# Layer 1 permutes six columns per round and takes its own product along; layers 2 and 3 move which tiles bring their values with them

## The chip, the cores and the metric

The kernel runs on one core of one Trainium2 chip. The metric is the device time of one execution in microseconds; with several executions it is their median. TensorE is written PE, VectorE DVE, ScalarE ACT, GpSimd POOL and SyncE SP; `PEq` or `DVEq` is an engine's sequencer.

## The reference

Four graph layers follow each other on N = 3125 nodes of 256 features and E = 53125 edges sorted by their end `dst`. Each layer adds its result to x after a normalization and a relu:

```
h = max(layernorm(x), 0)
L0: x += mean over heads of attention weights between the two ends of one edge
L1: x += h @ W1.T + b1 + mean_over_edges(h[nbr]) @ W2.T + b2
L2: x += layernorm(Wo(softmax over the edges of a node of Q[dst].(K[src] + 0.2 rel)) * V[src]) ...)
L3: hid = max([f[row], f[col], elem] @ A1 + ab1, 0); w = exp(leaky(hid @ A2 + ab2) - max)
    x += segment_sum(w * f[col]) / segment_sum(w)     with f = relu(h @ W1 + b1) @ W2 + b2, 4 heads
```

Layers 1 and 3 sum edges by `src` (edge_index[0]) and fetch rows of `dst`; layer 2 sums by `dst` and fetches rows of `src`. So edges are needed in two orders.

## The kernel before

**Edges.** Nodes are split into 25 buckets of 125. In either order the edges lie in tiles of 128 that belong to one bucket each: 440 tiles, two to a unit (UT = 2), 220 units, four units to a round (RING = 4), 55 rounds (NIT). Every edge stage is a ring over four buffers. POOL's program is written out without a loop and issues one indirect DMA for each tile, a gather of 128 rows; the other engines loop over rounds. All waits are on semaphores that count units or tiles.

**The front** (0 to 818 us) finds for every edge its place in both orders. The records of the first order are scattered to HBM by 416 indirect DMAs on POOL, one for each column of 128 edges. Of the second order's 416 columns, 196 (EC - PERM) are scattered the same way by `scatter_records` (L243 to L251), 60 of them (DST_L1) at the end of layer 1 and 136 at the start of layer 2. The other 220 (PERM = NU) are put in order by matmuls.

**Layer 1** (`layer_1`, L855) gathers rows of h (L185), DVE makes a 0/1 matrix of each tile (L241) and PE sums the tile's rows by node (L923), after which DVE adds the sums to the bucket's accumulator (L280). In each unit one column of the second order rides along: DVE flags its lanes (L957), ACT makes three scaled copies (L910) and the flags of its tile from a square and a relu over 448 columns (L906, L912), and PE adds three 128x448 matmuls to one PSUM bank (L927). DVE begins each round with eight register loads of the buckets' numbers (L263). After the loop come two dense products over 25 node blocks: h times W1 (own, fill at L976) and the mean times W2 (fill at L981). Both use `turn_and_multiply` (L193) on PE and `feed_products` (L220) on DVE, in groups of five blocks. Between them the whole accumulator is scaled by the inverse counts (L978 to L980). Meanwhile POOL scatters its 60 columns in groups of four; a group waits for the landing of the group before the last.

**Layer 2, keys** (`layer_2_scores`, L1000). DVE normalizes x, and a dense stage with three products for each block makes q, k and v (L1167), which SP stores group by group as the table `tab_kv` (L1057, L1058). DVE then adds two biases to h and x (L1172, L1173), clears v where a node has edges (L1178), waits for the second order's records, which SP reads back once POOL's last scatter has landed (L1060), and unpacks them (L1185 to L1197); only then can POOL gather. In units 0 to 2 of a round the gather brings key and value together (2 KB for each edge), and SP spills the values to `v_edges` (L1065); the buffer may be gathered into again when its spill has landed. In unit 3 (ALONE) it brings the key alone. DVE adds and multiplies (L1220, L1225) on what PE computed (L1142, L1145).

**Layer 2, values** (`layer_2_values`, L1369). Units 0 to 2 are read back by SP (256 KB each), unit 3 is gathered from the table (L1407). DVE weighs one tile of a unit (L1462), ACT the other (L1419), PE sums (L1434), DVE adds two units later (L280).

**Layer 3.** `layer_3_scores` (L1726) gathers 516-word rows of `tab_dst`, or in unit 3 (BOTH) 774-word rows of `tab_both` that hold the features as well; SP spills those features to `feats_edges` (L1757). DVE adds (L1846) and takes relu and product (L1852). `layer_3_pool` (L1863) is built like layer 2's values: units 0 to 2 are gathered (L1915), unit 3 is read back (L1894).

## Time and profile before

| | us |
|---|---|
| median of 3 runs (lowest, highest) | 4214.99 (4213.78, 4218.62) |
| the profiled execution's own time | 4218.32 |
| its span | 4216.5 |
| busy PE, DVE, ACT, POOL | 2711.3, 2998.1, 2115.8, 2527.6 |
| DMA queue of POOL, of SP | 358.62 MB, 154.31 MB |

Busy times are sums over stages that differ; a stage is read by its own window of the span. "Idle before, from X" names what ended an engine's idle time; "issue" means that nothing visible did. A gather's row on POOL shows the making of its descriptors, not the transfer.

### The profile page before, as it was taken

The numbers are of one execution on the slowest core, as the hardware profiler recorded it, in microseconds if no ns is written. First come the engines' busy times: TensorE is split into PE (matmuls) and PEld (weight loads), VectorE is DVE, ScalarE is ACT, GpSimd is POOL, SyncE is SP. The second block draws the span as 40 slices with busy tenths as digits, with TensorE's granted clock in tenths as the row PEclk, the third lists the DMA queues.
The fourth block names the chain that finished last, engine by engine and source line by source line (L and its number), as shares of the span: only waits on it lengthen the run. The fifth ranks groups of instructions, "written<-read, shape, count | busy, mean of one in ns | idle before, by whom it ended". The sixth has DMA issues, their size and how long they took to land. (4 is left out here: it accounts for less than half of the span.)

```text
span 4216.5 us, 77358 instructions
## 1 busy us (share of the span) xinstructions
PE 2711.3 (64%) x12873; PEld 1845.2 (44%) x12874; DVE 2998.1 (71%) x8443; ACT 2115.8 (50%) x9848; POOL 2527.6 (60%) x2434
## 2 busy tenths in 40 slices
PE   0310566476666760999997577678857777756664
PEld 0210344233333550666665344455645655634442
DVE  6886444455555663888887888854369999987776
ACT  2000344377777100555554566512259999965553
POOL 1787777477777777666775222200057777757774
PEclk9955555599999985999999899988989999988887
DMA  1111100133333120787886455401267877854444
GB/s 69 32 14 20 32 2 2 45 104 105 105 105 105 20 61 26 230 240 233 242 242 183 119 151 156 124 20 62 62 184 228 231 230 230 229 132 139 139 139 112
DMA packets 259026, 516.73 MB, mean 123 GB/s; under 512 B 66947, under 2 KB 152170, under 8 KB 257965
## 3 DMA queue, kind: packets, MB, share of 16 engines
q0 software_dynamic: 137824, 358.62, 31.3%
q1 hardware_dynamic: 120970, 154.31, 11.6%
q10 hardware_dynamic: 170, 3.20, 0.2%
q14 instruction: 50, 0.40, 0.0%
q8 instruction: 12, 0.20, 0.0%
HBM read 422.88 MB, written 92.99 MB: 122 GB/s over the span
## 5 line engine op out<-in xcount | busy, mean ns | idle before, releaser
L250 POOL DMA_INDIRECT rec_src<-front_src_sorted,front_src_place x416 | 466.9, 1122 | 208.7 <-issue 128.8
L1790 ACT ACTIVATE l3b_hid<-l3b_hid 128x129 f32<-128x129 f32 x1760 | 519.9, 297 | 37.7 <-DVE l3b_hid L1852 33.1
L1815 PE MATMUL l3b_ps<-l_hid_src,l3b_sel_turned 126*128 x1760 | 442.4, 393 | 142.3 <-DVE l3b_hid L1846 142.1
L185 POOL DMA_INDIRECT l_rows<-tab_h,edge_others x440 | 416.6, 947 | 188.3 <-issue 131.3
L1771 POOL DMA_INDIRECT l3b_rows<-tab_dst,edge_others x330 | 372.3, 1128 | 129.0 <-issue 54.8
L1815 PEld LDWEIGHTS l3b_ps<-l_hid_src,l3b_sel_turned 126*128 126x128 f32 x1760 | 316.9, 190 | 231.0 <-issue 193.3
L1090 POOL DMA_INDIRECT l2a_rows<-tab_kv,edge_others x330 | 313.0, 949 | 163.8 <-issue 99.4
L1946 PE MATMUL l3c_ps<-l3c_weighted,l3c_sel 128*125 128x260 f32 x880 | 282.9, 465 | 171.8 <-DVE l3c_sel L241 75.9
L1915 POOL DMA_INDIRECT l3c_rows<-tab_both,l_feats_at x330 | 319.4, 968 | 101.4 <-issue 74.4
L923 PE MATMUL l_ps<-l_rows,l_sel 128*125 128x257 f32 x880 | 249.7, 407 | 172.3 <-DMA l_rows<-tab_h,edge_others 136.6
L1434 PE MATMUL l2c_ps<-l2c_weighted,l2c_sel 128*125 128x260 f32 x880 | 263.1, 429 | 120.8 <-DVE l_v L280 96.5
L1111 ACT ACTIVATE l2a_keys<-l2a_keys 128x64 f32<-128x64 f32 x880 | 213.8, 244 | 252.8 <-DVE l2a_keys L1225 252.8
L1790 ACT ACTIVATION_READ_ACCUMULATOR l3b_hid<-l3b_hid (+1 forms) x1760 | 329.0, 187 | 0.0
L1931 ACT ACTIVATE l3c_weighted<-l3c_rows,l_score 128x64 f32<-128x64 f32 x880 | 233.5, 336 | 177.1 <-DMA l3c_rows<-tab_both,l_feats_at 176.3
L1407 POOL DMA_INDIRECT l2c_rows<-tab_kv,dst_pieces x110 | 106.9, 971 | 320.9 <-DVE l2c_weighted L1462 134.0
L1946 PEld LDWEIGHTS l3c_ps<-l3c_weighted,l3c_sel 128*125 128x125 f32 x880 | 177.6, 221 | 276.7 <-DVE l3c_acc L280 208.1
L1419 ACT ACTIVATE l2c_weighted<-l2c_rows,l_score 128x64 f32<-128x64 f32 x880 | 233.4, 336 | 129.6 <-DMA l2c_rows<-tab_kv,dst_pieces 105.2
L910 ACT ACTIVATE l_lane_pieces<-l_lane_flags,dst_pieces 128x128 f16<-128x128 f16 x660 | 214.3, 387 | 151.5 <-DVE l_lane_flags L957 151.5
L1852 DVE SCALAR_TENSOR_TENSOR l3b_hid<-l3b_hid,l3b_a 128x516 f32<-128x516 f32 x440 | 283.4, 682 | 0.0
L280 DVE TENSOR_TENSOR l_acc<-l_acc,l_ps 125x257 f32 x440 | 185.5, 421 | 137.5 <-PE l_ps L923 103.8
L923 PEld LDWEIGHTS l_ps<-l_rows,l_sel 128*125 128x125 f32 x880 | 153.0, 192 | 271.9 <-DVE l_acc L280 117.0
L1142 PE MATMUL l2a_ps<-l2a_rel_wide,l2a_k 64*128 64x256 f32 x880 | 249.6, 404 | 29.6 <-DVE l2a_keys L1225 28.6
(364 smaller groups left out, 7475.6 us busy)
## 6 DMA issues: line engine op xcount, KB each, us to landing
v_edges<-l2a_rows SPq DMA_DIRECT2D x165, 256.0 KB
l2c_rows<-v_edges SPq DMA_DIRECT2D x165, 256.0 KB
feats_edges<-l3b_rows_both SPq DMA_DIRECT2D x55, 256.0 KB
l3c_rows<-feats_edges SPq DMA_DIRECT2D x55, 256.0 KB
tab_both<-l3a_both_out SPq DMA_DIRECT2D x5, 1889.6 KB
l_rows<-tab_h,edge_others POOLq DMA_INDIRECT x440, 2.7
rec_src<-front_src_sorted,front_src_place POOLq DMA_INDIRECT x416
tab_dst<-l3a_both_out POOLq DMA_DIRECT2D x5, 1259.8 KB, 25.5
```

What stands on the lines that cost most here:

```text
L185: pool.indirect_dma_start(rows(k, j), None, table, bass.IndirectOffsetOnAxis(ap=index[:, tile:tile + 1], axis=0)).then_inc(got[k], 16)
L250: pool.indirect_dma_start(rec, bass.IndirectOffsetOnAxis(ap=place[:, k:k + 1], axis=0), records[:, k, :], None).then_inc(group_done[n % 2] ...
L923: last = pe.matmul(ps_sum[:, k % 2 * UT + j, 0:D + 1], sel[:, k, j, 0:NR], rows[:, k, j, :], start=True, stop=True)
L1090: pool.indirect_dma_start(rows[:, k, j, :], None, b["tab_kv"], bass.IndirectOffsetOnAxis(ap=c["other"][:, 1, tile:tile + 1], axis=0)).then ...
L1142: pe.matmul(ps[:, 4 + k % 2, j * D:(j + 1) * D], sel_turned[0:REL, k, j, 128:256], rel_wide[:].rearrange("r h d -> r (h d)"), start=True, ...
L1434: last = pe.matmul(ps[0:NR, k * UT + j, 0:D + H], sel[:, k, j, 0:NR], weighted[:, k, j, :], start=True, stop=True)
L1771: pool.indirect_dma_start(rows_both[:, j, :] if k == BOTH else rows_own[:, k, j, :], None, b["tab_both"] if k == BOTH else b["tab_dst"], b ...
L1790: last = act.activation(units, units, ACT.Copy, accum_out=score[:, bass.ds((i * RING + k) * UT + j, 1), hd])
L1815: last = pe.matmul(ps[:, 2 + 2 * j + half, 0:HA // 2], sel_turned[0:NR + 1, k, j, :], hid_src[:, bass.ds(buckets[k * UT + j], 1), half * ( ...
L1852: dve.scalar_tensor_tensor(hid[:, k, j, :], hid[:, k, j, :], 0.0, a2[:], ALU.max, ALU.mult).then_inc(weighted, 1)
L1915: pool.indirect_dma_start(rows[:, k, j, :], None, b["tab_both"].rearrange("n (k w) -> (n k) w", w=FW), bass.IndirectOffsetOnAxis(ap=b["fea ...
L1946: last = pe.matmul(ps[0:NR, k * UT + j, 0:D + H], sel[:, k, j, 0:NR], weighted[:, k, j, :], start=True, stop=True)
```

## The change

It has six parts.

1. Layer 1 orders six columns in a round instead of four. Column five: DVE makes its lane flags and tile flags, ACT the three scaled copies. Column six: DVE makes all of it. PE adds six matmuls for the two. PERM becomes 330, so 86 columns are left to scatter: 26 in layer 1 (two groups of 13) and 60 in layer 2.
2. Layer 1's own product runs in rounds 5 to 54, one block in two rounds; PE, DVE and the loop body are written out twice for it.
3. The scaling by the inverse counts moves into the fill of the remaining dense stage.
4. Layer 2's two bias additions move into the dense stage, before the take of v.
5. Layer 2's values are joined in units 0 and 2 only; units 1 and 3 gather the key alone and later the value alone.
6. Layer 3's features ride along in three tiles of eight: both tiles of unit 3 and the second of unit 1.

```diff
-PERM = NU
-DST_L1 = 15 * GROUP_DST
+PERM_IT = RING + 2
+PERM = NIT * PERM_IT
+GROUP_L1 = 13
+DST_L1 = 2 * GROUP_L1
+JOINED = range(0, RING, 2)
+BOTH = {(RING - 1, 0): 0, (RING - 1, 1): 1, (1, 1): 2}
...
@@ layer_1, POOL
-            scatter_records(pool, c["dst_place"], c["dst_sorted"], rec_dst, 0, DST_L1, 0, group_done, GROUP_DST)
+            scatter_records(pool, c["dst_place"], c["dst_sorted"], rec_dst, 0, DST_L1, 0, group_done, GROUP_L1)
@@ ACT, after the four units of a round
+                act.wait_ge(fifth_flagged, at(i, 1, 1))
+                wait_for(act, fifth_permuted, at(i, 1, 0))
+                for p in range(3):
+                    last = act.activation(lane_pieces[:, RING, p, :], lane_flags[:, RING, :], ACT.Copy, ...
@@ PE
+                    if half == 0 and k == 1:
+                        turn_own(n)
+                    if half == 1 and k == 1:
+                        multiply_own(n)
...
+                pe.wait_ge(fifth_ready, at(i, 1, 1))
+                for p in range(3):
+                    last = pe.matmul(ps_perm, lane_pieces[:, RING, p, :], tile_flags[:, RING, :], start=False, ...
+                pe.wait_ge(sixth_ready, at(i, 1, 1))
+                for p in range(3):
+                    last = pe.matmul(ps_perm, lane_pieces[:, RING + 1, p, :], tile_flags[:, RING + 1, :], ...
@@ DVE
+            def flag_fifth(i):
+                wait_for(dve, fifth_permuted, at(i, 1, 0))
+                dve.tensor_scalar(tile_flags[:, RING, :], iota[:], c["dst_tile"][:, column], 0.0, ALU.add, ALU.is_equal)
+                dve.tensor_scalar(lane_flags[:, RING, :], iota[:, 0:128], c["dst_lane"][:, column], None, ALU.is_equal)
+            def make_sixth(i):
+                wait_for(dve, sixth_permuted, at(i, 1, 0))
+                dve.tensor_scalar(tile_flags[:, RING + 1, :], iota[:], c["dst_tile"][:, column], 0.0, ALU.add, ALU.is_equal)
+                for p in range(3):
+                    last = dve.tensor_scalar(lane_pieces[:, RING + 1, p, :], iota[:, 0:128], c["dst_lane"][:, column],
+                                             c["dst_pieces"][:, p, column], ALU.is_equal, ALU.mult)
...
                 for k in range(RING):
                     flag_lanes(i, k)
+                    if k == 2:
+                        flag_fifth(i)
+                    if k == 1:
+                        make_sixth(i)
+                    if half == 0 and k == 0:
+                        fill_own(n)
+                    if half == 0 and k == 3:
+                        take_own(n)
+                    if half == 1 and k == 3:
+                        add_own(n)
                     select(i, k, 2)
...
-            feed_products(dve, lambda b, slot: dve.tensor_copy(slot, h[:, b, :]), add_to_x, ..., own)
-            step(dve.tensor_tensor(acc[:, :, 0:D], acc[:, :, 0:D], wide(total), ALU.mult))
-            feed_products(dve, lambda b, slot: dve.tensor_copy(slot, acc[:, b, 0:D]), add_to_x, ..., dense)
+            feed_products(dve, lambda b, slot: dve.tensor_scalar(slot, acc[:, bass.ds(b, 1), 0:D]..., total[:, bass.ds(b, 1)], None, ALU.mult), ...
@@ layer_2_scores, DVE
+            dve.wait_ge(ends_loaded, 32)
+            def take_product(n, m, product):
+                if m == 2:
+                    dve.tensor_tensor(x[:, n, :], x[:, n, :], bias[:, 5, :], ALU.add)
+                    dve.tensor_tensor(h[:, n, :], h[:, n, :], bias[:, 4, :], ALU.add)
+                return dve.tensor_tensor(nodes[m][:, n, 0:D], product, bias[:, m, :], ALU.add)
...
-            for n in range(NB):
-                dve.tensor_tensor(h[:, n, :], h[:, n, :], bias[:, 4, :], ALU.add)
-                last = dve.tensor_tensor(x[:, n, :], x[:, n, :], bias[:, 5, :], ALU.add)
@@ layer_2_scores, SP; POOL and layer_2_values follow
-                for k in range(ALONE):
+                for k in JOINED:
@@ layer_2_values, POOL
-            for u in range(ALONE, NU, RING):
+            for u in range(1, NU, 2):
@@ layer_3_scores, SP
-                sp.wait_ge(got[BOTH], at(i, 16 * UT, 16 * UT))
-                sp.dma_start(b["feats_edges"][:, bass.ds(i * UT, UT), :], rows_both[:, :, HA:HA + D]).then_inc(spilled, 16)
+                for k in (1, RING - 1):
+                    sp.wait_ge(got[k], at(i, 16 * UT, 16 * UT))
+                    sp.dma_start(b["feats_edges"][...], rows_both[:, mine[0]:mine[-1] + 1, HA:HA + D]).then_inc(spilled[k], 16)
@@ layer_3_pool, POOL
-                if k == BOTH:
+                if (k, 0) in BOTH:
                     continue
...
                 for j in range(UT):
+                    if (k, j) in BOTH:
+                        continue
```

## Rows read from the trace of the kernel before

**Rows 1.** Windows by stage: length, busy us PE, PEld, DVE, ACT, POOL, clock, DMA.

```profile
824.00:1397.00 573.00, 384.90 (x1540) 212.18 (x1540) 323.67 (x1103) 424.09 (x1099) 423.31 (x447) 0.96 0.38 105
1397.00:1437.00 40.00, 29.00 (x150) 23.32 (x150) 29.83 (x80) 0.00 (x0) 31.05 (x30) 0.97 0.03 2
...
1486.00:1590.00 104.00, 76.70 (x350) 63.55 (x350) 67.51 (x160) 0.22 (x1) 79.12 (x70) 0.87 0.20 55
1590.00:1616.00 26.00, 0.00 (x0) 0.00 (x0) 25.42 (x78) 0.00 (x0) 20.94 (x14) 0.53 0.18 51
1616.00:1688.00 72.00, 0.00 (x0) 0.00 (x0) 4.59 (x8) 0.00 (x0) 46.54 (x49) 0.50 0.06 14
1688.00:2299.00 611.00, 573.46 (x2648) 411.45 (x2648) 512.02 (x1557) 342.82 (x1974) 417.62 (x440) 0.99 0.80 236
...
2347.00:2727.00 380.00, 263.12 (x880) 158.62 (x880) 317.56 (x1102) 247.72 (x1100) 106.86 (x110) 0.94 0.54 153
...
3088.00:3733.00 645.00, 492.00 (x2204) 379.50 (x2204) 637.01 (x1551) 597.31 (x3742) 497.81 (x440) 0.99 0.79 226
...
3751.00:4184.00 433.00, 282.93 (x880) 177.57 (x880) 329.23 (x1106) 249.56 (x1101) 319.41 (x330) 0.87 0.49 134
```

**Rows 2.** Line 185 on POOL, layer 1 (ns min/median/max, first, last start).

```profile
L185 POOL DMA_INDIRECT l_rows<-tab_h,edge_others x440: 942/946/1027, 824.0 to 1387.0; - x147
```

**Rows 3.** DVE's rounds in layer 1; a wait, 900:1380 (us, times, longest).

```profile
1101.51 0.29 DVE L957 TENSOR_SCALAR l_lane_flags<-iota,dst_lane 128x128 f16<-128x128 f32 x1 [2.07 <-issue]
...
1111.67 0.28 DVE L957 TENSOR_SCALAR l_lane_flags<-iota,dst_lane 128x128 f16<-128x128 f32 x1 [2.06 <-issue]
...
DVE l_acc L280 <- PE l_ps L923: 69.1, 95, 2.6
```

**Rows 4.** Single DVE lines: ns min/median/max, first and last start.

```profile
L1204 DVE TENSOR_SCALAR l2a_k<-iota,edge_records x446: 267/279/500, 1689.9 to 2296.3; 128x125 f32<-128x125 f32 x149
...
L1205 DVE TENSOR_SCALAR l2a_k<-iota,edge_records x446: 233/246/468, 1690.1 to 2296.5; 128x64 f32<-128x64 f32 x149
...
L752 DVE TENSOR_SCALAR front_arena<-x_nodes,front_stats x25: 395/400/442, 415.5 to 423.3; 125x256 f32<-125x256 f32 x25
...
L1178 DVE TENSOR_SCALAR l_v<-l_v,l2a_empty x25: 332/353/544, 1607.2 to 1614.6; 125x256 f32<-125x256 f32 x25
```

**Rows 5.** In order of time, 1488 to 1689 us: start, us, engine line.

```profile
1488.70 6.82 DVE L143 TENSOR_TENSOR l_out<-x_nodes,l2a_stats 125x6400 f32<-125x6400 f32 x1
1488.96 7.39 POOL L250 DMA_INDIRECT rec_dst<-dst_sorted,dst_place  x1 [0.30 <-issue]
...
1684.62 0.94 DVE L1185 TENSOR_TENSOR edge_records<-edge_records,edge_others 128x448 f32<-128x448 f32 x1 [67.28 <-DMA edge_records<-rec_dst]
...
1688.85 1.17 POOL L1090 DMA_INDIRECT l2a_rows<-tab_kv,edge_others  x1 [10.29 <-DVE l2a_unpacked L1192]
```

**Rows 6.** Dense stage's end in layer 2; DMA rate, 1586:1610 in 40 slices.

```profile
1589.44 0.43 DVE L1167 TENSOR_TENSOR l_v<-l2a_ps,l2a_bias 125x256 f32 x1 [0.46 <-PE l2a_ps L216]
...
GB/s 14 4 0 4 0 4 0 8 94 79 108 119 97 117 112 121 108 109 102 117 120 119 110 117 118 119 121 39 0 0 0 0 0 0 0 0 0 17 0 4
```

**Rows 7.** Waits in layer 2's key stage, 1688:2299: us, times, longest.

```profile
POOL l2a_rows L1090 <- DMA v_edges<-l2a_rows: 47.4, 51, 2.9
...
DVE l2a_keys L1220 <- DMA l2a_rows<-tab_kv,edge_others: 23.7, 30, 1.5
```

**Rows 8.** POOL and DVE in layer 2's value stage.

```profile
2506.23 0.94 POOL L1407 DMA_INDIRECT l2c_rows<-tab_kv,dst_pieces  x1 [4.40 <-ACT l2c_weighted L1419]
...
2507.18 0.48 DVE L241 TENSOR_SCALAR l2c_sel<-iota,edge_records 128x125 f32<-128x125 f32 x2 [0.89 <-issue]
```

**Rows 9.** Layer 3's scores, 3088:3733: packets, MB, share of 16 DMA engines.

```profile
q0 software_dynamic: 35200, 130.80, 72.4%
q1 hardware_dynamic: 15104, 14.69, 6.6%
```

**Rows 10.** Line 1915 on POOL, layer 3's pooling.

```profile
L1915 POOL DMA_INDIRECT l3c_rows<-tab_both,l_feats_at x330: 940/946/2931, 3751.1 to 4170.7; - x165
```

More of the change, by code:

```diff
@@ L1037, in layer_2_scores @@
         got = [sem(f"got{k}") for k in range(RING)]
-        spilled = [sem(f"spilled{k}") for k in range(ALONE)]
+        spilled = {k: sem(f"spilled{k}") for k in JOINED}
         dst_loaded, v_stored, score_cleared, scored_1 = sem("dst_loaded"), sem("v_stored"), sem("score_cleared"), sem("scored_1")
@@ L1062, in spill @@
             def spill(i):
-                for k in range(ALONE):
+                for k in JOINED:
                     sp.wait_ge(got[k], at(i, 16 * UT, 16 * UT))
-                    sp.dma_start(b["v_edges"][:, bass.ds((i * RING + k) * UT, UT), :], rows[:, k, :, D:2 * D]).then_inc(spilled[k], 16)
+                    sp.dma_start(b["v_edges"][:, bass.ds((i * RING + k) * UT, UT), :], rows[:, k // 2, :, D:2 * D]).then_inc(spilled[k], 16)
             each_round(sp, NIT, spill)
-            for k in range(ALONE):
+            for k in JOINED:
                 sp.wait_ge(spilled[k], 16 * NIT)
@@ L1385, in unit_got @@
         def unit_got(eng, i, k):
[L1386 removed]
+            eng.wait_ge(got[k], at(i, 16 * UT, 16 * UT) if k not in JOINED else at(i, 16, 16))
         @block.sync
@@ L1392, in load @@
             def load(i):
-                for k in range(ALONE):
+                for k in JOINED:
                     wait_for(sp, weighted_ready, at(i, RING, k + 1 - RING))
@@ L1747, in layer_3_scores, with row_of @@
         got = [sem(f"got{k}") for k in range(RING)]
-        spilled = sem("spilled")
+        spilled = [sem(f"spilled{k}") for k in range(RING)]
         block = phase.ctx.enter_context(nc.Block())
+        own_slots = [(k, j) for k in range(RING) for j in range(UT) if (k, j) not in BOTH]
+        def row_of(k, j):
+            return rows_both[:, BOTH[k, j], :] if (k, j) in BOTH else rows_own[:, own_slots.index((k, j)), :]
         @block.sync
@@ L1881, in layer_3_pool @@
         got = [sem(f"got{k}") for k in range(RING)]
+        back = {k: sem(f"back{k}") for k, j in BOTH if j}
         block = phase.ctx.enter_context(nc.Block())
         def unit_got(eng, i, k):
-            eng.wait_ge(got[k], at(i, 16, 16) if k == BOTH else at(i, 16 * UT, 16 * UT))
+            alone = sum((k, j) not in BOTH for j in range(UT))
+            if alone:
+                eng.wait_ge(got[k], at(i, 16 * alone, 16 * alone))
+            if alone < UT:
+                eng.wait_ge(back[k], at(i, 16, 16))
         @block.sync
```

146 lines of the change are left out of this document (99 added, 47 removed).

## The prediction

> **What bounds the kernel now.** I read it stage by stage, since each stage has a bound of its own. The windows come first [rows 1]: POOL is busy 423 of 573 us in layer 1's edge loop, DVE 324, ACT 424, PE 385. But POOL's gathers are issued back to back, 440 of them from 824 to 1387 [rows 2], 1.28 us each; its row shows 0.95 us, so the rest is issue time and POOL is the bound. DVE has slack: 69.1 us of waits for PE in 480 us [rows 3]. After the loop, 40 us hold layer 1's own product and the scaling [rows 1]. Layer 2 begins with a dense stage (104 us), 26 us of bias and clearing work, and 72 us in which DVE does next to nothing while POOL finishes its scatters [rows 1]; the wait for the records that follow them is 67.28 us long, and the first gather starts at 1688.85 [rows 5]. The key stage is close to PE's limit, 573 of 611 us busy [rows 1], but POOL waits 47.4 us for spills and DVE 23.7 us for rows [rows 7]. Layer 2's values and layer 3's scores are DVE's: 318 of 380 with 0.89 us of unhidden loads at each round's start [rows 1, 8], and 637 of 645 [rows 1]. Layer 3's pooling does the same DVE work as layer 2's values (1106 and 1102 instructions, 329 and 318 us), yet takes 433 against 380 us [rows 1]: 330 gathers from 3751 to 4171 [rows 10] are 1.27 us each, and POOL is the bound.
>
> **Part by part.**
>
> *Layer 1's loop.* POOL's eight gathers make a round of 10.2 us: two rounds begin 10.16 us apart [rows 3] (the whole loop, with start and end, is 573/55 = 10.4). DVE has 1.44 us of waits in a round (69.1 us in 48 rounds) [rows 3], so 8.7 us of work, of which 2.07 are register loads. Added for columns five and six: two tile flags of 448 columns, one lane flag and three pieces of 128 columns. A `tensor_scalar` of 125 columns takes 279 ns, one of 64 columns 246 [rows 4]: 61 columns cost 33 ns, about two columns a clock tick, and the fixed part of a row is half covered by its neighbours. 448 columns so need about 0.36 us start to start, at half that rate 0.53; two-pointer forms are slower (400 against 353 ns for 256 columns, rows of L752 and L1178) [rows 4]. I take 0.45 for each tile flag and 0.22 for each of the four small ones: 1.8 us (bounds 1.5 and 2.1). The own product adds a fill, a take and an add for each two rounds; the window that holds it now shows 80 DVE instructions in 29.8 us [rows 1], 0.37 each: about 0.47 us a round with its waits (0.4 to 0.6). DVE's round is then 8.7 + 1.8 + 0.5 = 11.0 us. It passes POOL's 10.2, so DVE becomes the bound: 50 rounds x 0.82 = 41, four without own product x 0.3 = 1, less about 5 because the last gathers no longer end late: **+37 us** (bounds +18 and +65). ACT gets three copies more, 7.7 + 1.0 = 8.7 us a round, PE six matmuls at 0.25 (385 us for 1540) and half an own product, 7.0 + 1.5 + 0.7 = 9.2 [rows 1]; both stay under 11.0. In PE's queue the next unit's sums stand behind the wait for columns five and six, which ACT and DVE finish about a microsecond before they are wanted: nothing, as long as that holds (see the rival).
>
> The Trainium skill (SBUF — State Buffer, on the port pair shared by VectorE and GpSimd) says that a two-port VectorE operation shuts GpSimd's descriptor making out for its whole length, and this speaks against more DVE work beside gathers. This trace agrees where DVE works long: a scatter took 7.39 us beside a 6.82 us operation [rows 5]. In layer 1 gathers stay at a median of 946 ns beside short operations [rows 2], so I charge nothing here.
>
> *Layer 1's tail.* The 40 us of own product and scaling go; the copy of the order and the two small operations on counts stay (1 us), and 25 fills become pointer forms (+0.05 us each): **-38** (-40 to -35). POOL has 26 scatters of 1.27 us, 33 us, under the remaining dense stage.
>
> *Layer 2 up to its first gather.* POOL has 60 scatters instead of 136, 76 us, plus some 14 us if two long DVE operations block it as one did [rows 5], under the dense stage and what precedes it. So the DVE chain bounds. The dense stage ends at 1589.9 as before; PE is its bound (v's take waited 0.46 us) [rows 6], so the 50 additions (26 us of window, 78 instructions, so 16 us for 50) hide there but for about 1.3 us. What they covered until now shows: SP's last two stores run from 1590.8 to 1606.2 (the filled slices) [rows 6], and the clearing of v must wait for them. Then come 25 clearings at 0.3 (8 us), a memset and small things (2.3), and 4.2 us of unpacking to the gather [rows 5]: 1589.9 + 1.3 + 16.3 + 8 + 2.3 + 4.2 = 1622, against 1688.85: **-67** (-74 to -58).
>
> *Layer 2's keys.* One unit of four no longer spills: 250 KB less gathered and 256 KB less spilled a round, a fifth of the stage's bytes, which work at 0.80 of the DMA engines [rows 1]. The 47.4 and 23.7 us of waits [rows 7] shrink; PE's 573 us and a start of about 8 are the floor, 581. I take half of the way and a bit, **-20** (-36 to 0), since two units still wait for spills.
>
> *Layer 2's values.* POOL issues 220 gathers, 280 us of 380; it stood idle 4.40 us before each pair [rows 8], so unit 1's pair fits in between. **+1** (0 to +8).
>
> *Layer 3's scores.* POOL's count is the same. Gathered bytes rise by 7.3 MB, spilled ones by 7.2 MB, on 145.5 MB; the share of the DMA engines goes from 79% to about 86% [rows 9]. DVE is the bound, and rows land early enough now. In the key stage of layer 2 such a load (0.80) came with waits, so not nothing: **+8** (0 to +35).
>
> *Layer 3's pooling.* Five gathers a round instead of six: 275 x 1.27 = 350 us, under the 380 us that DVE took for the same work in layer 2. 380 + 3 for the reduction ahead + 4 because POOL keeps only 0.5 us of slack a round: 387 against 433, **-46** (-55 to -20). SP's read-back grows by one tile a round.
>
> *Sum.* 37 - 38 - 67 - 20 + 1 + 8 - 46 = -125. From the profiled execution's 4218.3 this gives 4093; that execution is 3.3 above the median of its runs, so 4090 as a median.
>
> **The rivals.**
>
> A. *Layer 1 stays POOL's.* If all six small operations run at the low bound and half of the 2.07 us of loads hides behind DVE's new backlog, DVE's round is no longer than 10.2: the loop costs 0 instead of +37, 4053. For it: only the queue's own waits expose the loads. Against: 11.0 is well above it.
>
> B. *POOL is slowed by a full DVE.* In layer 3's scores, where DVE hardly pauses, 440 gathers share the 637 us that it is busy [rows 1], 1.45 us each. The same pitch in layer 1 makes a round 11.6 and the loop 33 us longer than forecast: 4123. The page on SBUF named above gives this outcome, by its lock. Against: layer 3's operations are 516 columns with two inputs, layer 1's 128.
>
> C. *Layer 3's scores become the DMA engines'.* At 86% the landings come late each round; at the upper bound, 27 us over my term: 4117.
>
> D. *Pooling does not drop to DVE's time*, because DVE and ACT wait for rows that five gathers in 6.35 us still bring just in time: it stays near 420, 4123. This is also the case in which the change does not do what it says for its last part.
>
> E. *Slower than before.* The place is PE's queue at the end of each round of layer 1: the sums of the next unit stand behind columns five and six. If ACT, waiting for DVE's late flags, and PE, waiting for ACT, form one chain, the wait repeats 55 times. It must reach 2.3 us a round (a round of 13.3) to eat the other 125 us; beyond that the kernel is slower, 4244 at 2.8 us. PE's load of 9.2 us speaks against it.
>
> **How the numbers follow.** Forecast 0.58, A 0.13, B 0.09, C 0.08, D 0.09, E 0.03. A measurement of this kernel can tell about 0.2%, 8 us, from no change. A to D are all faster by more than that; so faster 0.95, same 0.02 (E near its turning point), slower 0.03. Most of the forecast's own spread comes from layer 1's loop (+18 to +65) and the pooling; the range 4035 to 4145 takes in A to D and the likelier bounds and leaves out the ends where several terms miss together.
>
> **What would show it.** In layer 1's window, a round of 11.0 us, POOL with pauses that DVE's chain ends, and no DVE wait for PE; 448-column rows of about 0.45 us. DVE's 67 us wait gone, replaced by some 16 us behind the stores of v, and the first gather about 67 us earlier in its layer. Pooling near 387 with DVE busy over 80%, layer 3's scores within 10 us. The forecast is wrong if layer 1's loop keeps its 573 us or passes 640, if the pooling stays above 410, or if the key stage does not fall.

## The result, and the profile after

The changed kernel takes **4042.4 us**, median of 4 runs (4037.2 to 4046.1), beside 4214.5 (4213.8 to 4218.6) for the kernel before on the same chip: a ratio of 0.9589, 95% interval 0.9572 to 0.9605, so 172 us less. The forecast was 4090 with a range of 4035 to 4145. The profiled execution took 4046.1 us, its span is 4044.3.

The windows of the changed kernel by stage, columns as in [rows 1]:

```profile
824.00:1412.00 588.00, 457.67 (x2015) 264.82 (x2016) 421.88 (x1509) 481.68 (x1264) 425.58 (x447) 0.97 0.37 103
1412.00:1452.00 40.00, 31.24 (x157) 23.66 (x154) 27.71 (x80) 0.00 (x0) 18.47 (x20) 1.00 0.02 1
1452.00:1564.00 112.00, 74.91 (x341) 62.26 (x342) 87.09 (x227) 0.22 (x1) 70.85 (x60) 0.85 0.21 61
1564.00:1595.00 31.00, 2.25 (x11) 1.62 (x9) 16.08 (x47) 0.00 (x0) 0.64 (x1) 0.57 0.21 71
1594.00:2172.00 578.00, 571.31 (x2648) 412.65 (x2648) 522.77 (x1555) 357.98 (x1975) 418.20 (x440) 0.98 0.68 200
2220.00:2590.00 370.00, 253.08 (x880) 150.64 (x880) 318.25 (x1105) 242.66 (x1100) 208.31 (x220) 0.98 0.53 157
2951.00:3599.00 648.00, 495.12 (x2204) 381.89 (x2204) 638.49 (x1551) 595.11 (x3727) 497.06 (x440) 0.99 0.82 247
3619.00:4004.00 385.00, 257.80 (x874) 158.17 (x875) 320.75 (x1102) 247.88 (x1101) 264.65 (x276) 0.94 0.54 150
```

Windows have round ends, so for the differences I cut each trace at the first start of a stage's first gather (for layer 2's begin, of its first weight load) and the last start of its last DVE operation:

| stage | before, us | after, us | difference | forecast |
|---|---|---|---|---|
| layer 1's edge loop | 573.0 | 587.9 | +14.9 | +37 |
| its tail, to layer 2's begin | 81.2 | 41.4 | -39.8 | -38 |
| layer 2 up to its first gather | 210.7 | 140.8 | -69.9 | -67 |
| layer 2's keys | 609.4 | 576.7 | -32.7 | -20 |
| layer 2's values | 379.3 | 368.2 | -11.1 | +1 |
| layer 3's scores | 639.8 | 647.3 | +7.5 | +8 |
| layer 3's pooling with its start | 453.6 | 408.1 | -45.5 | -46 |
| all else, with the ends | 1269.5 | 1273.9 | +4.4 | 0 |

The sum is -172 against -125. The five terms besides the loop, the keys and the values came out within 5 us; those three were 22, 13 and 12 us too dear.

**Layer 1's loop.** Four views of the changed kernel: line 190's gathers, the waits in 900:1380, three round starts on DVE, and the six new operations in order of time.

```profile
L190 POOL DMA_INDIRECT l_rows<-tab_h,edge_others x440: 940/946/1191, 824.3 to 1402.4; - x147
```

```profile
DVE l_lane_flags L1007 <- issue: 93.8, 46, 2.3
DVE l_acc L285 <- DVE l_acc L285: 3.0, 20, 0.2
```

```profile
1082.07 0.29 DVE L1007 TENSOR_SCALAR l_lane_flags<-iota,dst_lane 128x128 f16<-128x128 f32 x1 [2.26 <-issue]
...
1084.06 0.44 DVE L1023 TENSOR_SCALAR l_tile_flags<-iota,dst_tile 128x448 f16<-128x448 f32 x1
1084.42 0.85 DVE L1025 TENSOR_SCALAR l_lane_pieces<-iota,dst_lane,dst_pieces 128x128 f16<-128x128 f32 x3
1085.19 0.47 DVE L246 TENSOR_SCALAR l_sel<-iota,edge_records 128x125 f32<-128x125 f32 x2
...
1086.67 0.45 DVE L1013 TENSOR_SCALAR l_tile_flags<-iota,dst_tile 128x448 f16<-128x448 f32 x1
1087.04 0.35 DVE L1014 TENSOR_SCALAR l_lane_flags<-iota,dst_lane 128x128 f16<-128x128 f32 x1
1087.23 0.48 DVE L246 TENSOR_SCALAR l_sel<-iota,edge_records 128x125 f32<-128x125 f32 x2
...
1092.23 0.29 DVE L1007 TENSOR_SCALAR l_lane_flags<-iota,dst_lane 128x128 f16<-128x128 f32 x1 [1.81 <-issue]
...
1102.71 0.29 DVE L1007 TENSOR_SCALAR l_lane_flags<-iota,dst_lane 128x128 f16<-128x128 f32 x1 [2.27 <-issue]
```

DVE no longer waits for PE; the 69.1 us of [rows 3] are gone, and only the loads at the round's start stay ("issue"). Read start to start, the flag of 448 columns takes 0.36 us (its row shows 0.44), three pieces 0.77, the second flag 0.37 and its lane flag 0.19: 1.69 us a round. The busy times of these rows add up to 2.09; neighbours overlap. POOL's gathers keep their median of 946 ns.

**Between layer 1 and the keys.** In order of time, DVE and POOL where the first gather becomes ready, then the scatters' line:

```profile
1581.06 6.65 DVE L1269 TENSOR_SCALAR l_v<-l_v,l2a_empty 125x256 f32<-125x256 f32 x25 [13.26 <-DMA tab_kv<-l_v]
...
1590.13 0.95 DVE L1276 TENSOR_TENSOR edge_records<-edge_records,edge_others 128x448 f32<-128x448 f32 x1
```

```profile
1594.36 1.16 POOL L1179 DMA_INDIRECT l2a_rows<-tab_kv,edge_others  x1 [46.84 <-DVE l2a_unpacked L1283]
```

```profile
L255 POOL DMA_INDIRECT rec_dst<-dst_sorted,dst_place x86: 952/958/7389, 1403.7 to 1546.6; - x86
```

The last scatter starts at 1546.6, and nobody waits for the record any more, where DVE waited 67.28 us in [rows 5]. What is late next is the wait for the stores of v, 13.3 us.

**Keys and pooling.** The waits for spills in the key stage (47.4 us in [rows 7]), and the pooling's gathers, 275 where [rows 10] had 330:

```profile
POOL l2a_rows_alone L1176 <- DMA v_edges<-l2a_rows: 15.5, 51, 0.3
...
POOL l2a_rows L1179 <- DMA v_edges<-l2a_rows: 3.1, 4, 0.9
```

```profile
L2024 POOL DMA_INDIRECT l3c_rows<-tab_both,l_feats_at x275: 940/946/2929, 3620.1 to 3996.2; - x138
```

PE is busy 571 of 578 us in the keys: the floor. DVE's wait for rows there, 23.7 us in [rows 7], is no longer on the list.

### The profile page after: what moved, and what is told of

It reads as the page before. It is cut to its first block and busy times, and to the rows that moved or that the text cites. A ratio compares the mean times of both kernels' runs of the same rounds, so it can differ in the third digit from the quotient of the medians.

```text
span 4044.3 us, 79158 instructions
## 1 busy us (share of the span) xinstructions
PE 2723.1 (67%) x13203; PEld 1849.0 (46%) x13204; DVE 3068.5 (76%) x8772; ACT 2182.2 (54%) x10013; POOL 2457.1 (61%) x2379
## 5 line engine op out<-in xcount | busy, mean ns | idle before, releaser
L1871 POOL DMA_INDIRECT l3b_rows<-tab_dst,edge_others x275 | 318.8, 1159 | 118.7 <-issue 69.2
L2055 PE MATMUL l3c_ps<-l3c_weighted,l3c_sel 128*125 128x260 f32 x880 | 259.4, 429 | 149.5 <-ACT l3c_weighted L2036 84.7
L1499 POOL DMA_INDIRECT l2c_rows<-tab_kv,dst_pieces x220 | 208.3, 947 | 209.4 <-DVE l2c_weighted L1554 63.2
L1526 PE MATMUL l2c_ps<-l2c_weighted,l2c_sel 128*125 128x260 f32 x880 | 253.1, 413 | 119.4 <-DVE l_v L285 90.8
L2024 POOL DMA_INDIRECT l3c_rows<-tab_both,l_feats_at x275 | 264.3, 961 | 113.0 <-issue 57.1
L1179 POOL DMA_INDIRECT l2a_rows<-tab_kv,edge_others x220 | 209.2, 951 | 130.5 <-issue 62.5
L2055 PEld LDWEIGHTS l3c_ps<-l3c_weighted,l3c_sel 128*125 128x125 f32 x880 | 159.1, 200 | 249.6 <-DVE l3c_acc L285 184.3
L964 PE MATMUL l_ps<-l_rows,l_sel 128*125 128x257 f32 x880 | 233.9, 389 | 36.4 <-DMA l_rows<-tab_h,edge_others 35.1
L1526 PEld LDWEIGHTS l2c_ps<-l2c_weighted,l2c_sel 128*125 128x125 f32 x880 | 150.6, 191 | 221.7 <-DVE l_v L285 156.3
L1234 PE MATMUL l2a_ps<-l2a_q,l2a_k 125*128 x880 | 251.6, 409 | 0.0
```

Source lines behind the costliest of these rows:

```text
L1234: last = pe.matmul(ps[:, 2 + k % 2, j * D:(j + 1) * D], sel_turned[0:NR, k, j, 0:128], q[:, bass.ds(buckets[k * UT + j], 1), :].rearrange( ...
L1526: last = pe.matmul(ps[0:NR, k * UT + j, 0:D + H], sel[:, k, j, 0:NR], weighted[:, k, j, :], start=True, stop=True)
L1871: pool.indirect_dma_start(row_of(k, j), None, b["tab_both"] if (k, j) in BOTH else b["tab_dst"], bass.IndirectOffsetOnAxis(ap=c["other"][: ...
L2024: pool.indirect_dma_start(rows[:, k, j, :], None, b["tab_both"].rearrange("n (k w) -> (n k) w", w=FW), bass.IndirectOffsetOnAxis(ap=b["fea ...
L2055: last = pe.matmul(ps[0:NR, k * UT + j, 0:D + H], sel[:, k, j, 0:NR], weighted[:, k, j, :], start=True, stop=True)
```

## The experiments

The kernel before took 4217.3 us beside e1 to e4, 4213.0 beside e5 to e8, 4224.6 beside e9 to e11 (on the same chip as e5 to e8) and 4215.7 beside e12. So whole times are compared by their ratio to the kernel before. "By ratio" in the text is the difference of a ratio from 0.9589 times 4214.5 us. Each interval reaches some 6 to 11 us to either side, so stages carry more than totals. Stages in us, cut as above:

| run | ratio (95%) | loop | tail | to first gather | keys | values | scores | pooling |
|---|---|---|---|---|---|---|---|---|
| changed | 0.9589 (0.9572, 0.9605) | 587.9 | 41.4 | 140.8 | 576.7 | 368.2 | 647.3 | 408.1 |
| e1_joined3 | 0.9646 (0.9620, 0.9672) | 587.4 | 44.0 | 141.4 | 605.1 | 366.5 | 646.2 | 407.1 |
| e2_both2 | 0.9671 (0.9650, 0.9692) | 587.7 | 43.2 | 138.7 | 575.3 | 367.1 | 638.8 | 452.6 |
| e3_own_behind | 0.9607 (0.9588, 0.9626) | 576.8 | 75.4 | 141.5 | 574.4 | 375.8 | 645.2 | 400.5 |
| e4_bias_behind | 0.9592 (0.9574, 0.9611) | 587.5 | 44.0 | 145.0 | 570.7 | 376.9 | 643.7 | 402.1 |
| e5_five | 0.9611 (0.9592, 0.9631) | 574.5 | 44.6 | 169.2 | 570.2 | 371.6 | 639.1 | 405.7 |
| e6_extra | 0.9628 (0.9610, 0.9646) | 610.4 | 42.5 | 140.3 | 573.4 | 368.2 | 642.4 | 407.0 |
| e7_aligned | 0.9559 (0.9541, 0.9576) | 580.5 | 43.1 | 141.4 | 570.6 | 367.6 | 642.4 | 407.5 |
| e8_v_on_act | 0.9584 (0.9558, 0.9611) | 586.3 | 44.1 | 144.9 | 570.5 | 367.3 | 641.0 | 408.3 |
| e9_shifted | 0.9563 (0.9538, 0.9588) | 577.1 | 42.6 | 140.7 | 580.4 | 368.4 | 647.8 | 411.5 |
| e10_clears_late | 0.9572 (0.9548, 0.9596) | 587.9 | 44.8 | 131.7 | 579.1 | 369.8 | 644.5 | 411.3 |
| e11_both4 | 0.9609 (0.9587, 0.9631) | 587.7 | 45.0 | 138.7 | 578.9 | 371.5 | 657.6 | 405.0 |
| e12_both_mended | 0.9533 (0.9519, 0.9546) | 576.6 | 44.4 | 131.6 | 580.3 | 367.1 | 639.8 | 409.9 |

The table has a yardstick in it. Where a stage's code is the changed kernel's, its time still spreads: keys 570 to 580, values 366 to 377, pooling 400 to 411, scores 639 to 648, and the stretch up to the first gather 138.7 to 141.5. Each stage time is that of one profiled execution. A single difference below some 8 us in the four edge stages, or 3 us up to the first gather, proves nothing. Part of the spread goes with the kernel and not with chance; see the values below.

**e1_joined3.** Part 5 of the change undone.

```diff
-JOINED = range(0, RING, 2)
+JOINED = range(0, RING - 1)
...
-            for u in range(1, NU, 2):
+            for u in range(RING - 1, NU, RING):
```

> Against the changed kernel (4042.4 us), with part 5 alone undone (three units of four joined in layer 2). Theory: part 5 gave the 33 us of the key stage and also the 11 us of layer 2's value stage, which I had costed at +1. Then the key stage is back at about 609 us with POOL waits for the spills of some 47 us, the value stage at about 376 with DVE waits for PE near 18 us, and the whole about 4086. Rival: the value stage's 11 us come from something that differs between executions (its granted clock was 0.94 before and 0.98 after); then the value stage stays near 365 here, and the whole is about 4075.

The keys are back at 605.1 (+28.4) and the values stay at 366.5: the rival's picture. Part 5 gave the keys' time and not the values'. The waits in the key stage of this run, POOL's and DVE's:

```profile
POOL l2a_rows L1179 <- DMA v_edges<-l2a_rows: 46.1, 49, 2.8
```

```profile
DVE l2a_keys L1311 <- issue: 50.6, 45, 2.8
DVE l2a_keys L1311 <- DMA l2a_rows<-tab_kv,edge_others: 29.9, 37, 1.6
```

POOL's 46.1 us for spills and DVE's 29.9 for rows are those of [rows 7], with PE busy 571 us as ever. So the floor is PE, and three joined units lift the stage off it.

**e2_both2.** Part 6 undone.

```diff
-BOTH = {(RING - 1, 0): 0, (RING - 1, 1): 1, (1, 1): 2}
+BOTH = {(RING - 1, 0): 0, (RING - 1, 1): 1}
...
-                for k in (1, RING - 1):
+                for k in (RING - 1,):
...
```

> With part 6 alone undone (two tiles of eight ride along in layer 3). Theory: 330 gathers of about 1.3 us bound the pooling again: it is back at about 449 us between the end of the scores and the last product, the score stage falls from 647 to 640, the whole is about 4042 + 44 - 7.5 = 4079. Rival: the score stage's 7.5 us are not due to the third tile; then it stays at 647 and the whole is about 4086. Second rival: the pooling fell through something else than the number of gathers; then the whole stays near 4042.

Pooling 452.6 (+44.5), scores 638.8 (-8.5), by ratio +35 us for the whole (expected 37). The theory holds for the pooling. The scores moved as expected too, but they took 639.1 us in e5 with three tiles, so their 8 us are not settled.

**e3_own_behind.** Layer 1's own product behind the loop.

```diff
-            with eng.Fori(1, OWN_FROM) as i:
+            with eng.Fori(1, NIT) as i:
                 body(i)
-            with eng.Fori(0, NB) as n:
-                body(n * 2 + OWN_FROM, n, 0)
-                body(n * 2 + (OWN_FROM + 1), n, 1)
...
+            turn_and_multiply(pe, slots, ident, ps_turned, turned_slots, [w[:, 0]], ps_product, own)
...
+            feed_products(dve, lambda b, slot: dve.tensor_copy(slot, h[:, b, :]), add_to_x, slots, ps_turned, turned_slots, ps_product, own)
```

> With layer 1's own product behind the loop again, and the six columns kept. Theory: DVE bounds layer 1's loop now. Without fill, take and add (0.86 us in two rounds) its round falls from 10.3 to 9.9, below POOL's 10.2, so the loop is POOL's again at 573 to 576 us (-12 to -15), and the product costs about 30 us behind it: the whole is 4042 - 14 + 30 = 4058. Rival: POOL bounds the loop already and DVE only stands beside it; then the loop stays at 588 and the whole is 4072.

The loop falls by 11.1 us to 576.8, the tail grows by 34.0. POOL's list of waits in this loop has nothing but issue. Theory, with the loop 1 us above its band and the product 4 dearer: putting the product inside costs 11 us and saves 34. The round itself did not fall to the expected 9.9: DVE's rounds start 10.11 us apart up to 1210 us and 10.00 from 1230 on, where POOL alone needs 10.00, so DVE still sets most of the loop by a tenth of a microsecond. By ratio the whole grew by 8 us, not 23: the other stages, whose code is the same, came out 10 us shorter in sum (pooling -7.6, values +7.6, all outside the named stages -6.2, the rest -4), which is within the spread.

**e4_bias_behind.** Part 4 undone.

```diff
-                if m == 2:
-                    dve.tensor_tensor(x[:, n, :], x[:, n, :], bias[:, 5, :], ALU.add)
-                    dve.tensor_tensor(h[:, n, :], h[:, n, :], bias[:, 4, :], ALU.add)
...
             dve.sem_inc(nodes_ready, 1)
+            dve.wait_ge(ends_loaded, 32)
+            for n in range(NB):
+                dve.tensor_tensor(h[:, n, :], h[:, n, :], bias[:, 4, :], ALU.add)
+                last = dve.tensor_tensor(x[:, n, :], x[:, n, :], bias[:, 5, :], ALU.add)
+            step(last)
```

> With the bias additions of layer 2 behind the dense stage again. Theory: the wait for the stores of v (13.3 us of DVE now) takes their place, so 50 additions of 0.33 us, 16.5 us, fit in it but for about 3 us, and the dense stage is 2.6 us shorter without them: the first gather of the key stage moves by -1 to +2 us and the whole stays at 4042 within 3. Rival: hiding the additions is worth what they take, 16 us less their 1.3 in the stage: the whole is 4055 or more.

DVE in order of time in this run: the last addition and the clearing right behind it.

```profile
1586.12 0.43 DVE L1265 TENSOR_TENSOR x_nodes<-x_nodes,l2a_bias 125x256 f32<-125x256 f32 x1
1586.81 6.65 DVE L1270 TENSOR_SCALAR l_v<-l_v,l2a_empty 125x256 f32<-125x256 f32 x25
```

The clearing has no wait in front of it: the additions filled the 13.3 us and ran over. The first gather came 4 us later in its layer (expected -1 to +2), the whole is the same by ratio (+1 us). Hiding 16 us of additions was worth some 4, hardly more than the spread of this stretch, since a wait took their place.

**e5_five.** Five columns instead of six, so 55 scatters more. Layer 2's 115 are not a multiple of four, so they go in groups of five.

```diff
-PERM_IT = RING + 2
+PERM_IT = RING + 1
-GROUP_DST = 4
+GROUP_DST = 5
...
-                    if k == 1:
-                        make_sixth(i)
```

> Changed kernel with five columns in layer 1's loop instead of six (each column left to DVE costs it one flag of 448 columns and three pieces, 1.12 us a round), so 115 scatters instead of 60 remain, 89 of them in layer 2 and its lead-in instead of 60. Theory: DVE's round falls from 10.3 to 9.2, below POOL's, so the loop takes 573 to 577 us (-11 to -15); the last scatter moves from 1546.6 to about 1572 and the record is loaded by about 1580, still ahead of the unpacking at 1590, so the rest keeps its time: the whole is about 4030. Rival: the scatters no longer fit, the unpacking waits for the record and the first gather comes 10 us or more later than its stage allows: 4040 or more. Second rival: DVE doesn't bound the loop; then it stays at 588 and the whole at 4042.

The loop is 574.5 us, POOL's time: the first theory's half holds. The rest fell, because my count in the expectation was wrong: 115 scatters lie in layer 2, not 89. The rival came, with 28.4 us: the last scatter starts at 1601.3 us, not 1572. DVE in layer 2 of this run:

```profile
1608.18 0.95 DVE L1269 TENSOR_TENSOR edge_records<-edge_records,edge_others 128x448 f32<-128x448 f32 x1 [30.47 <-DMA edge_records<-rec_dst]
```

The sixth column costs 13 us in the loop and saves 28 behind it.

**e6_extra.** One more operation a round on DVE.

```diff
+        spare = sb("spare", [128, NT], F16)
...
+                dve.tensor_scalar(spare[:], iota[:], c["dst_tile"][:, column], 0.0, ALU.add, ALU.is_equal)
```

> Changed kernel with one more flag of 448 columns a round on DVE in layer 1's loop, written to a spare tile that nobody reads. Theory: DVE bounds the loop, so its 0.36 us count in each of 55 rounds: +20 us, loop 608, whole 4062. Rival: POOL still sets the round and DVE stands near it; then 0 to +5.

POOL's waits for PE in 900:1380, in the changed kernel and in this one:

```profile
POOL l_rows L190 <- PE l_ps L964: 19.0, 23, 0.9
...
POOL l_rows L190 <- PE l_ps L965: 49.4, 68, 1.0
```

The loop grew by 22.5 us, 0.41 in each round, and POOL waits more for the sums that DVE's selections feed: DVE sets this loop.

**e7_aligned and e9_shifted.** Two ways to begin the load of the buckets at a multiple of four elements.

```diff
-                buckets = load_buckets_before(nc, mybir.EngineType.DVE, c["bucket"][:, 0], i, 1)
+                if isinstance(i, int):
+                    buckets = load_buckets_before(nc, mybir.EngineType.DVE, c["bucket"][:, 0], i, 1)
+                else:
+                    buckets = load_buckets(nc, mybir.EngineType.DVE, c["bucket"][:, 0], i * RING * UT - 2 * UT, 5 * UT)[UT:]
```

> Changed kernel whose layer 1 loop loads its buckets from element 8i-4 (ten of them, two unused) instead of eight from 8i-2. The load takes 1.85 us there, and 0.60 in the two other loops, which load from a multiple of four. Theory: where the load begins makes the difference. Then it takes under 1 us, DVE's gap at the round's start falls from 2.27 to about 1.0, its round to about 9.1, and POOL sets the loop again: 573 to 577 us, whole about 4029. Rival: the load is slow for another reason (what the loop holds, or its place); then the loop stays at 588 or grows with two elements more, and the whole is 4042 or above.

```diff
+            step(dve.tensor_copy(bucket_late[:, UT:NT], c["bucket"][0:1, 0, 0:NT - UT]))
...
+                    buckets = load_buckets(nc, mybir.EngineType.DVE, bucket_late, i * RING * UT)
```

> Changed kernel with a copy of layer 1's buckets shifted by two elements (one copy of 448 numbers ahead of the loop), so that the round loads eight of them from element 8i. Theory: the start of the load sets its time (1.85 us from 8i-2, 1.07 for ten from 8i-4), and eight from a multiple of four take 0.60 as in the other loops. DVE's round falls to about 9.1 to 9.5 and POOL alone sets the loop: about 574, as with five columns, against 588 changed and 580.5 with ten elements; whole 4042 - 14 = 4028. Rival: eight from 8i cost what ten do, and the loop stays at 580.

The load's line in layer 1 in the changed kernel, in e7 and in e9 (ns min/median/max):

```profile
L268 DVEq TENSOR_LOAD <-bucket x53: 1841/1845/1880, 853.7 to 1389.8; - x53
```

```profile
L268 DVEq TENSOR_LOAD <-bucket x52: 1062/1067/1082, 856.7 to 1370.9; - x52
```

```profile
L268 DVEq TENSOR_LOAD <-l_bucket_late x54: 594/598/621, 855.4 to 1385.7; - x54
```

Eight elements from 8i-2 take 1.85 us, ten from 8i-4 take 1.07, eight from 8i take 0.60. The loops follow: 587.9, 580.5, 577.1. The last has POOL waiting 0.9 us for PE and is all but POOL's own. By ratio the whole gains 13 and 11 us, with intervals that overlap the changed kernel's, so the loop is the evidence. The load was as slow in the kernel before (a median of 1847 ns in its layer 1), but cost nothing there, as POOL was the bound: the change put it on the path.

The start is not the whole cause. Behind the loops of the changed kernel stand two short loads, two elements from 438 in layer 1, then four from 436 in layer 2's values:

```profile
L268 DVEq TENSOR_LOAD <-bucket x1: 526/526/526, 1410.0 to 1410.0; - x1
```

```profile
L268 DVEq TENSOR_LOAD <-bucket x1: 353/353/353, 2587.0 to 2587.0; - x1
```

Four took less time than two, and layer 1's first load, six elements from 0, took 1055 ns. So DVE's loads were quick where start and count are both multiples of four, and slower with one loose pair, at either end; with a pair at both ends, as in eight from 8i-2, slowest. Why was not tried.

**e8_v_on_act.** The stores of v on ACT's queue.

```diff
-                sp.dma_start(to[:, :, D:2 * D], v[:, nodes, 0:D]).then_inc(v_stored, 16)
...
+            for g in range(NB // TG):
+                act.wait_ge(dense[4], TG * 3 * (g + 2))
...
+                act.dma_start(to[:, :, D:2 * D], v[:, nodes, 0:D]).then_inc(v_stored, 16)
```

> Changed kernel whose stores of v are issued from ACT's queue, not behind those of k on SP's. Theory: DVE's 13.3 us wait for them in layer 2 is partly the queue's order; with two queues it falls to about 7, and the first gather comes 5 to 7 us earlier: whole about 4036. Rival: the transfers themselves fill the time and the wait stays at 13, or ACT is held up by its own waits for the dense stage and the dense stage grows: 4042 or above.

The theory fell: DVE's wait is 16.7 us, not 7, the first gather came 4 us later, and the ratio is the same. The order in SP's queue is not what makes the stores late. The dense stage up to v's last take was 0.7 us longer, so ACT did not hold it up either. The transfers fill the time, as the rival had it: between that take and the landing both kernels move 2.2 MB (the last groups of k and v, 1.28 MB, and the record), at 110 to 112 GB/s with one queue (1570:1576) or two (1578:1586) except for a burst at 261 to 272 GB/s.

**e10_clears_late.** The clearing of v behind the first selections.

```diff
-            dve.wait_ge(v_stored, 16 * (NB // TG))
-            for n in range(NB):
-                dve.tensor_scalar(v[:, n, 0:D], v[:, n, 0:D], empty[:, n:n + 1], None, ALU.mult)
-            step(dve.tensor_copy(v[:, :, D:D + H], empty[:].unsqueeze(2).to_broadcast([NR, NB, H])))
...
             for u in range(3):
                 select(0, 0, u)
+            dve.wait_ge(v_stored, 16 * (NB // TG))
+            for n in range(NB):
+                dve.tensor_scalar(v[:, n, 0:D], v[:, n, 0:D], empty[:, n:n + 1], None, ALU.mult)
+            step(dve.tensor_copy(v[:, :, D:D + H], empty[:].unsqueeze(2).to_broadcast([NR, NB, H])))
```

> Changed kernel with the clearing of v (6.7 us and its wait for the stores) moved behind the unpacking of the record and the first selections of the key stage. Theory: the first gather then waits only for the stores and the unpacking, both done by about 1582 instead of 1594.4, while 6.7 us of clearing lie beside the first rows' landing: first gather -12, key stage +3 to +5, whole 4042 - 8 = 4034. Rival: the record's load stands behind the stores in SP's queue and lands later than 1580, or the clearing holds up the first keys by as much; then 4042.

DVE in order of time in this run:

```profile
1584.62 0.96 DVE L1272 TENSOR_TENSOR edge_records<-edge_records,edge_others 128x448 f32<-128x448 f32 x1 [5.70 <-DMA edge_records<-rec_dst]
...
1592.17 7.79 DVE L1318 TENSOR_SCALAR l_v<-l_v,l2a_empty 125x256 f32<-125x256 f32 x25
```

The record's load, which stands behind the stores in SP's queue, lands at 1584.6, in part as the rival had it, so the first gather gains 9.1 us instead of 12. Of these some 2 are not the edit's: the dense stage took 111.3 us up to v's last take where it had 113.5, as it also did in e2 and e11, whose code is unchanged here and whose first gather came after 138.7. The edit is worth 7. The clearing now lies beside the first rows' way. By ratio the whole gains 7, inside its interval.

**e11_both4.** Four tiles of eight ride along.

```diff
-BOTH = {(RING - 1, 0): 0, (RING - 1, 1): 1, (1, 1): 2}
+BOTH = {(RING - 1, 0): 0, (RING - 1, 1): 1, (1, 0): 2, (1, 1): 3}
```

> Changed kernel with four tiles of eight riding along in layer 3 (220 gathers in the pooling instead of 275). Theory: the third tile took the pooling from POOL's bound to DVE's, so the fourth gives little: POOL's remaining waits go and the pooling falls from 408 to 390 at the most (a start of 21 us and the 367 that the same DVE work takes in layer 2), while the score stage grows by another 7.5 us and the weight of 0.82 on the DMA engines by 0.04: the whole between 4035 and 4045. Rival: POOL is still the bound in the pooling; then it falls by another 44 us and the whole to about 4006.

POOL's waits in the pooling, then the score stage's window:

```profile
POOL l3c_rows L2024 <- DVE l3c_weighted L2091: 102.9, 88, 2.4
```

```profile
2953.00:3611.00 658.00, 493.70 (x2204) 380.57 (x2204) 641.27 (x1550) 594.80 (x3726) 473.10 (x440) 0.99 0.85 265
```

POOL now idles 103 us of the pooling behind DVE, and the stage gains 3 us. The scores grow by 10. By ratio the whole is 8 us worse than with three tiles: the third tile took POOL off the path, and a fourth has nothing left to take.

**e12_both_mended.** The edits of e9 and e10 together.

> Changed kernel with both mends: the shifted copy of the buckets in layer 1 and the clearing of v behind the first selections in layer 2. Theory: they lie in different stages and don't touch each other, so the ratios to the kernel before add up: 0.9589 for the changed kernel, -0.0026 for the first mend and -0.0017 for the second, 0.9546, which is 18 us less than the changed kernel; layer 1's loop at 577, the first gather 132 us after layer 2's begin. Rival: the gains are within what differs from chip to chip; then the ratio is 0.957 or above.

4019.5 us, a ratio of 0.9533 (0.9519 to 0.9546): the intervals of this and of the changed kernel don't meet. The loop is 576.6, the first gather 131.6 after layer 2's begin, each as alone. It is 24 us less than the changed kernel by ratio, where 18 were expected; 20.5 are in these two places (11.3 and 9.2, of which 2 are the shorter dense stage again). It beats both kernels.

## Why the prediction came out 48 us too high

**Layer 1's loop: the mechanism was right, the size wrong.** DVE became the bound, as forecast; e6, e5 and e3 show it from both sides. The term that was mis-sized is DVE's round, 11.0 us forecast. The fills of the own product start from 896.4 to 1392.0 in the changed kernel, 24 intervals of two rounds, so 10.32 us a round. The added work was nearly right: 1.69 us of flags and pieces and 0.43 of own product (0.20 + 0.33 + 0.33 in two rounds), 2.12 against 2.27. So of the old round, taken as 8.7, 8.2 is left. The trace of before could have said so. Its loop begins with rounds that POOL doesn't bound yet; one of them, on DVE:

```profile
864.55 0.28 DVE L957 TENSOR_SCALAR l_lane_flags<-iota,dst_lane 128x128 f16<-128x128 f32 x1 [2.13 <-issue]
...
867.83 0.47 DVE L241 TENSOR_SCALAR l_sel<-iota,edge_records 128x125 f32<-128x125 f32 x2
868.39 0.42 DVE L280 TENSOR_TENSOR l_acc<-l_acc,l_ps 125x257 f32 x1
...
870.29 0.42 DVE L280 TENSOR_TENSOR l_acc<-l_acc,l_ps 125x257 f32 x1 [0.32 <-PE l_ps L923]
...
873.36 0.28 DVE L957 TENSOR_SCALAR l_lane_flags<-iota,dst_lane 128x128 f16<-128x128 f32 x1 [2.08 <-issue]
```

8.81 us from start to start, and still 0.6 of idle time in it: an add follows its selections by 0.39 where nothing holds it, and here by 0.56 (no bracket in the row) and 0.79. I had subtracted only the waits that the list puts down to PE, 1.44 us, and the list leaves such short ones out.

The other half of the mis-sizing is POOL's round. I had read 10.16 from one pair of rounds, and 1.28 us a gather from a stretch that holds the loop's start. Two round starts of the kernel before that lie 44 rounds apart:

```profile
901.66 0.29 DVE L957 TENSOR_SCALAR l_lane_flags<-iota,dst_lane 128x128 f16<-128x128 f32 x1 [2.07 <-issue]
...
1341.50 0.28 DVE L957 TENSOR_SCALAR l_lane_flags<-iota,dst_lane 128x128 f16<-128x128 f32 x1 [2.06 <-issue]
```

That is 10.00 us a round, eight gathers at 1.25. So DVE's 10.32 stands 0.32 above POOL's round, and 50 such rounds are 16 us: the loop's +15. By the forecast's own bases, 10.32 would have given 50 x 0.16 = 8, plus 1, less 5: +4. The 5 us that the loop's end was to give back did not come: from the last gather to the last add it is 9.8 us, 10.0 before. The four early rounds without own product took 35.9 us before and 40.4 now, but cost nothing by themselves: in both kernels the 41st gather starts 64.1 to 64.2 us after the first.

Rival A gave 4053, nearer than the forecast, but its mechanism did not come: POOL is not the bound, and the loads are in the open, 93.8 us of them in 46 rounds. Making them shorter was the largest gain of the mends that were tried. Rival E did not come: in 900:1380 no wait of DVE for PE is on the list, and POOL's waits for PE are 19.0 us in all.

**Rival B fell.** Beside a DVE busy 422 of 588 us, where it was 324 of 573, layer 1's gathers kept their median of 946 ns. In layer 3's scores gathers are held up, but not by how long DVE's operations are. Line 1945 (a `tensor_tensor` that reads one input from PSUM) and line 1951 (a `scalar_tensor_tensor` with both inputs in SBUF) have 516 columns each and take 0.69 us each. In order of time in the changed kernel, two of either on DVE, and a gather on POOL that starts beside them:

```profile
3200.44 1.29 DVE L1945 TENSOR_TENSOR l3b_hid<-l3b_rows_both,l3b_ps 128x516 f32<-128x516 f32 x2
...
3201.20 0.94 POOL L1871 DMA_INDIRECT l3b_rows_both<-tab_both,edge_others  x1 [0.30 <-issue]
...
3201.65 1.30 DVE L1951 SCALAR_TENSOR_TENSOR l3b_hid<-l3b_hid,l3b_a 128x516 f32<-128x516 f32 x2
...
3202.44 1.32 POOL L1871 DMA_INDIRECT l3b_rows<-tab_dst,edge_others  x1 [0.30 <-issue]
```

Of the stage's 440 gathers, 214 start beside line 1945: median 946 ns, none above 1050. 216 start beside line 1951: median 1320 ns, 206 above 1050. The kernel before shows the same two medians, 946 and 1320. So their length does not decide. What they read would fit; the two forms differ in kind as well, which no run here separates. By the rule of the Trainium skill (SBUF — State Buffer, "SBUF: two separate sides"), the port pair that VectorE and GpSimd share is an exclusive lock, which a VectorE operation with two SBUF inputs takes, against a GpSimd operation that reads SBUF, for the whole instruction. The trace agrees here: 0.37 us longer beside the two-input form, nothing beside the one with a PSUM input. Layer 1's adds (line 285) have a PSUM input as well, and the 145 gathers that start beside them keep 946 ns.

**Layer 1's tail, -38:** -39.8. e3 gives its parts: 34 for the own product, the other 6 for the scaling.

**Layer 2 to its first gather, -67:** -69.9, and by the forecast's own steps: the additions hidden, the wait for v's stores 13.3 instead of 16.3, the clearing 6.7 instead of 8. What the additions add to the dense stage, forecast 1.3, cannot be told: up to v's last take it took 111.2 us before and 113.5 after, but 114.0 in e4 without them and 111.4 in e2 with them. The step that said what is late next was the useful one; e4 prices it.

**Keys, -20:** -32.7, and -28.4 by e1. The floor was worked out at 581 and the stage reached 577. The step that failed is "half of the way and a bit": I let two joined units keep part of the wait of three. They keep almost none. At a share of 0.68 of the DMA engines instead of 0.80 the spills are back before POOL asks for them, 18.6 us of waits where 47.4 were, and all of that is under PE.

**Values, +1:** -11.1, and not a result of part 5, since e1 shows 366.5 without it. Two things differ between the profiled executions in this stage. One is the gap at each round's start, which is DVE's; one such row of the changed kernel and one of e4:

```profile
2303.17 0.48 DVE L246 TENSOR_SCALAR l2c_sel<-iota,edge_records 128x125 f32<-128x125 f32 x2 [0.77 <-issue]
```

```profile
2306.08 0.48 DVE L246 TENSOR_SCALAR l2c_sel<-iota,edge_records 128x125 f32<-128x125 f32 x2 [0.90 <-issue]
```

Its median is 0.77 in the changed kernel (368.2 us) and 0.88 to 0.90 in the kernel before, in e3 and in e4 (379.3, 375.8, 376.9), while the load in it takes 0.60 in all. Over 55 rounds 0.11 to 0.12 is 6 to 7 us. The ten other kernels have 0.77 to 0.79 there and took 366.5 to 371.6. In the pooling it is the other way round: e3 and e4 have 0.78 and took 400.5 and 402.1 us; the nine others with the same pooling code have 0.86 to 0.98 and took 406 to 411. So part of the table's spread goes with the kernel. The other thing is PE's granted clock, 0.94 of its full 2.4 GHz before and 0.98 after. What sets either stays open; that the gap goes with where the loop lies in DVE's program would fit and was not tried.

**Scores, +8:** +7.5, the size forecast, but within what the stage spreads. Rival C did not come: the share of the DMA engines rose to 0.82, not 0.86, and DVE stayed busy 638 of 648 us.

**Pooling, -46:** -45.5, and -44.5 by e2. Rival D did not come.

## What to carry to other kernels

Before costing an addition to an engine with slack, measure its round by what it does when nothing holds it up, and the bound's round over many rounds, not over one pair; idle time read off a list of waits is a lower bound, and near the crossing of two engines half a microsecond a round decides between nothing and 30 us. The first rounds of a loop, before its bound has filled the queue, show such a round. When an engine becomes the bound, look first at what it always did and nobody paid for: here a load of registers that cost nothing under POOL's bound and 11 us under DVE's. Each trade has an end that the wait list shows: the third tile took the gathers off the path, the fourth only cost; and hiding work that has a wait behind it is worth the work less the wait.

## What the hardware showed that I had not expected

A load of eight register values from SBUF takes DVE 0.60 us from element 8i or 8i-4, and 1.85 us from 8i-2; ten from 8i-4 take 1.07, four from 436 take 0.35 and two from 438 take 0.53. PE's loads of eight from 8i take 0.59 at best, but in layer 3's scores of the kernel before their median is 1.08 and the longest 1.49, so something else can slow such a load too. The Trainium skill (DMA: Bandwidth & Descriptors, "Latency and other measured facts") gives a floor of about 600 ns for such a load: the trace agrees for eight well-placed elements, and for four and for two it goes below, which decides.

DVE's operations of 128 to 448 columns cost 0.19 to 0.37 us start to start where their rows show 0.28 to 0.45.

A gather's descriptors took 1320 ns instead of 946 beside a DVE operation with two SBUF inputs, and 946 beside one of the same length with an input in PSUM.

The same stage of unchanged code differs by up to 11 us from one kernel's profiled execution to the next, so a whole-kernel difference of a few microseconds says nothing of its cause, and a stage's own difference does only beyond that.
